# First group's root behind image 20 with ten scales in the gate stage, the router's product for four images at once, and the third norm's squares on ScalarE

## The chip, the cores and the metric

The kernel runs on all 8 cores of one Trainium2 chip, each for its own four images of the output and without talking to the others. The metric is the device time of the slowest core in microseconds (us). A core has TensorE for matrix products (PE in the profile, with the loading of weights as PEld), VectorE (DVE), ScalarE (ACT), GpSimd (POOL) and SyncE (SP), which issues most DMA transfers.

## The reference

A batch of 32 images goes through a patch embedding and four residual blocks; an image has T = 1025 tokens of D = 64 channels. The recurrence of the third block runs over the images, so each core carries a stream of 32 through the first three blocks and puts out four of them. Cut to what the change touches:

```python
h = embed(x)                                            # + class token
h = h + attn0(layernorm(h))                             # gate stage: silu(h @ wg) @ wo + bias
z = layernorm(h)
weights = z @ wr + br                                   # router, one number a token
idx = top_k(weights, 512)[:, :511]                      # tokens that go through the MLP
y = (gelu(z[idx] @ w1 + b1) @ w2 + b2) * weights[idx]
h = h + (z + scatter(y))                                # processed + x, added to the stream
h = h + rnn(layernorm(h))                               # h_t = tanh(x_t @ w_x + h_(t-1) @ w_h + b)
h = h + transformer(rmsnorm(h))                         # attention and eight experts
```

The group norm of `attn0` works on groups of one channel, so the gate's recurrence drops out and its bias alone is left, folded into the weights.

## The kernel before

The whole stream of a core lies in SBUF: `HC[128, 32, 2, 257]` holds 32 images with the channels of two quarters of the tokens on the partitions (64 x 2) and 257 tokens a column block, `XN` the normed copy in the same form, `R` the four images that the core itself puts out. Four PSUM tiles `S[0]` to `S[3]` of 128x2x512 are handed from stage to stage. The stages of `front_phase` follow each other for all 32 images, one image a step; the order of each engine is written out by hand and semaphores tie them (`pe.wait_ge(split[n], ...)`).

A norm (`n` = 0, 1, 2) goes in these steps. Squares of an image's `HC` into one of four slots `sq` (L236 on ScalarE, L242 on GpSimd); `sums` (L260), four images at once on TensorE, each on 32 columns of the array, into `S[3]`; `take` (L269) copies the sums of a group of 16 images to `rs[g]`, `root` (L274, L276) makes the reciprocal root by Ln and Exp; `cut3` (L285 to L291) cuts it on VectorE into three bf16 parts `thirds[g]`; `spread_it` (L314, or `mm2` at L97) picks the row of one image back over 128 partitions by a product; `scale` (L330) multiplies `HC` with it into `XN`. The images that a core puts out itself are centred anew from `R` (`centre_own`, L97, with `copy_own`, L342).

*Gate stage.* Per image TensorE makes `gate` (L423), ScalarE the silu (L639), TensorE `gated_out` (L431), VectorE the addition to the stream (`add_y`, L754); GpSimd squares the new stream for norm 1. Images 11 to 31 get their norm-0 scale in the first 21 steps. After the silu of image `ROOT_AT` = 26 ScalarE loads the Ln and Exp table, makes the root of the first group and loads the silu table back; VectorE then cuts it.

*Scale stage.* TensorE runs through 32 spreads of norm 1, after the third of them the last sums, and between them (`PAIRS_AT`) 16 `router_pair` (L491: two images at once, each 64 columns of the array, weights `wr`) that gather the router's sums in `S[3]`, and one `router_root` (L501) that puts the roots in the same rows. VectorE makes the 32 scales, with the cutting of the second group behind the seventh. GpSimd adds each scaled image to the stream (L720), 32 of them, each behind its scale and its router pair.

*MLP with top-k.* TensorE's step i has four `widen` turns (u, L529, into `S[0]` and `S[1]`, each awaiting the gelu two turns back) and four `narrow` turns (y, L545, into `S[2]`) of the image before, in the order u0 u1 y0 u2 y1 y2 u3 y3. ScalarE's step has four gelus (L667) and the output activation to `XN` (L679), which frees `S[2]`. Beside it VectorE finds the 511 largest weights of each image by 31 steps of bisection on the bits (L803 to L836): each counts on VectorE and sums the counts by a tiny product (`top_total`, L358), placed in TensorE's order every 3.5 turns from the eighth on. The weights then go through `sel_rows` in DRAM and come back by DMA, one row over 64 partitions, into four buffers `sel`; VectorE multiplies (`weigh`, L843) and adds to the stream (`end`, L849). From step 20 on (`CENTRE_AT`, `SUM_AT`, `SQUARE_AT`) the squares of norm 2 run too, the even images on GpSimd and the odd ones on ScalarE, four last ones behind the MLP on ScalarE, with the sums on TensorE after some steps. Then the recurrence starts.

The first lines of the top-k are the ones quoted:

```python
then(v.tensor_copy(u, S[3][:, 1, 0:CH]))                                   # L803
then(v.tensor_tensor(wts[:], S[3][:, 0, 0:CH], u, ALU.mult))               # L804
then(v.tensor_tensor(wts[:], wts[:], br[:].broadcast_to([128, CH]), ALU.add))   # L805
```

## Time and profile before

| | us |
|---|---|
| median of three runs | 817.24 |
| lowest and highest | 816.67, 832.34 |
| profiled execution, device time | 815.05 |
| its slowest core (3), first to last instruction | 813.3 |
| its eight cores | 806.7 to 813.3 |
| busy on core 3: PE, PEld | 695.3, 391.2 |
| busy on core 3: DVE, ACT, POOL | 553.3, 396.0, 168.0 |

Busy time is a sum over stages with different limits, so it doesn't say what bounds any of them. In a line of the timeline the first number is the start on the span's scale, the second the time that it covers, "xN" the number of instructions merged in it, and the brackets the idle time of that engine before it with what ended it. TensorE's f32 products count several records each.

### The profile page before, as it was taken

How to read it: one execution, taken by the hardware profiler on the slowest of the kernel's cores; microseconds unless marked ns; L12 is line 12 of the kernel's file. 1: busy time of each engine (PE TensorE's matmuls, PEld its weight loads, DVE VectorE, ACT ScalarE, POOL GpSimd, SP SyncE). 2: the span in 40 equal slices, each digit the busy share in tenths (PEclk: the TensorE clock that was granted, in tenths of full speed). 3: DMA queues.
4: the chain of work that ended last, by engine and by line, in shares of the span. 5: the costliest groups of instructions: out<-in, count | busy, mean ns of one | idle time of the engine just before them, and what ended most of it. 6: DMA issues, size and time to landing. Idle time of an engine off the chain costs nothing. (4 is left out here: it accounts for less than half of the span.)

```text
span 813.3 us, 20210 instructions; the slowest of 8 cores (806.7 to 813.3 us)
## 1 busy us (share of the span) xinstructions
PE 695.3 (85%) x8414; PEld 391.2 (48%) x8414; DVE 553.3 (68%) x1031; ACT 396.0 (49%) x671; POOL 168.0 (21%) x140
## 2 busy tenths in 40 slices
PE   5998886958999999696584699899989779999997
PEld 3654442625665555253463344444444345555554
DVE  1466765796553974554477788788873658988886
ACT  2344335115777787677542145554446644333332
POOL 0000553891000342000434511121113210000000
PEclk9898999978999999799887799999999989999999
DMA  8540000000002540000508304030000000000000
GB/s 191 125 120 1 2 2 1 2 1 2 2 2 84 177 141 28 1 2 1 189 30 148 59 10 51 10 53 1 2 1 1 1 2 3 15 3 15 2 16 15
DMA packets 18682, 30.69 MB, mean 38 GB/s; under 512 B 6078, under 2 KB 7872, under 8 KB 18464
## 3 DMA queue, kind: packets, MB, share of 16 engines
q1 hardware_dynamic: 18016, 28.35, 14.7%
q8 instruction: 67, 1.10, 0.6%
q10 hardware_dynamic: 576, 1.05, 0.3%
q14 instruction: 23, 0.19, 0.1%
HBM read 25.78 MB, written 3.55 MB: 36 GB/s over the span
## 5 line engine op out<-in xcount | busy, mean ns | idle before, releaser
L1647 DVE TENSOR_REDUCE mx<-pair 114x1 f32<-114x456 f32 (+3 forms) x188 | 108.2, 607 | 26.0 <-PE pair L1489 13.5
L1628 ACT ACTIVATE prob<-pair 128x684 f32<-128x684 f32 (+5 forms) x144 | 82.0, 595 | 82.4 <-PE pair L1538 60.1
L667 ACT ACTIVATE gelu_out<-front_ps,b 128x514 f32<-128x514 f32 x128 | 85.0, 691 | 65.9 <-PE front_ps L529 39.8
L1768 PE MATMUL pair<-HN,ex_w 64*64 64x257 f32 x1408 | 99.9, 397 | 0.9 <-ACT sq L1854 0.5
L1854 ACT ACTIVATE sq<-pair 128x514 f32<-128x514 f32 x88 | 52.8, 600 | 94.5 <-PE pair L1768 94.5
L242 POOL TENSOR_TENSOR sq<-HC 128x514 f32<-128x514 f32 x42 | 50.7, 1228 | 218.8 <-ACT HC L342 167.2
L1486 PE MATMUL pair<-k_stack,q_stack 96*114 96x456 bf16 (+3 forms) x240 | 75.1, 348 | 12.9 <-DVE mx L1647 7.1
L529 PE MATMUL front_ps<-XN,w 64*64 64x257 f32 x1024 | 83.6, 404 | 0.5 <-DVE XN L330 0.5
L1885 DVE TENSOR_TENSOR ex_hu<-sq,pair 128x514 f32<-128x514 f32 x88 | 60.6, 688 | 14.6 <-PE pair L1768 9.6
L1768 PEld LDWEIGHTS pair<-HN,ex_w 64*64 64x64 f32 x1408 | 48.0, 136 | 43.0 <-DVE ex_hu L1885 29.2
L545 PE MATMUL front_ps<-gelu_out,w2c 64*64 64x257 f32 x896 | 66.5, 384 | 0.2
L1535 PE MATMUL pair<-q_stack,k_stack 98*128 98x342 bf16 (+8 forms) x288 | 60.3, 281 | 5.9 <-ACT prob L1628 3.1
L1897 DVE TENSOR_TENSOR ex_hu<-ex_hu,pair 128x514 f32<-128x514 f32 x88 | 60.8, 691 | 6.3 <-PE pair L1768 3.2
L1787 PE MATMUL pair<-ex_hu,ex_w 64*64 64x257 f32 x704 | 55.4, 383 | 5.6 <-DVE ex_out L1874 5.4
L1486 PEld LDWEIGHTS pair<-k_stack,q_stack 96*114 96x114 bf16 x240 | 32.0, 138 | 50.4 <-DVE mx L1647 37.7
L330 DVE TENSOR_TENSOR XN<-HC,front_ps 128x514 f32<-128x514 f32 x64 | 42.0, 686 | 19.6 <-PE front_ps L97 9.9
L529 PEld LDWEIGHTS front_ps<-XN,w 64*64 64x64 f32 x1024 | 36.6, 136 | 26.6 <-ACT gelu_out L667 17.8
L1552 PE MATMUL pair<-prob,v 128*32 128x342 f32 (+8 forms) x576 | 47.2, 400 | 0.0
L1746 POOL TENSOR_TENSOR lden<-two,lden 128x342 f32<-128x342 f32 x12 | 10.9, 912 | 156.8 <-DVE lden L1711 156.8
L236 ACT ACTIVATE sq<-HC 128x514 f32<-128x514 f32 x54 | 31.3, 626 | 24.3 <-PE front_ps L260 23.7
L545 PEld LDWEIGHTS front_ps<-gelu_out,w2c 64*64 64x64 f32 x896 | 32.1, 132 | 17.8 <-ACT XN L679 6.6
L1535 PEld LDWEIGHTS pair<-q_stack,k_stack 98*128 98x128 bf16 (+1 forms) x288 | 26.7, 102 | 25.2 <-ACT prob L1628 9.7
(228 smaller groups left out, 1264.7 us busy)
## 6 DMA issues: line engine op xcount, KB each, us to landing
gelu_out<-in_patches SPq DMA_DIRECT2D x16, 393.5 KB
silu_sel_hid<-sel_rows SPq DMA_DIRECT2D x32, 128.5 KB, 3.5
sel<-sel_rows SPq DMA_DIRECT2D x32, 128.5 KB, 3.5
q_stack<-parts_d SPq DMA_DIRECT2D x24, 128.5 KB, 4.6
parts_d<-part SPq DMA_DIRECT2D x12, 192.8 KB, 6.7
k_stack<-parts_d SPq DMA_DIRECT2D x24, 64.2 KB, 4.8
ex_w<-in_ex_w SPq DMA_DIRECT2D x2, 704.0 KB, 5.2
out<-ex_out ACTq DMA_DIRECT2D x4, 257.0 KB, 2.7
```

Source lines behind the costliest of these rows:

```text
L529: last = nc.tensor.matmul(S[n % 2][rows(z), h, 0:CH], w1[rows(h), 128 * m + 64 * z:128 * m + 64 * z + 64], XN[rows(h), i, q, :], start=Tru ...
L545: last = nc.tensor.matmul(S[2][rows(h), q, 0:CH], (w2 if own(x) else w2c)[rows(z), m, :], gelu_out[rows(z), x % 2, m, q, h, :], start=turn ...
L667: nc.scalar.activation(gelu_out[:, i % 2, m, q, :, :], S[(4 * i + k) % 2][:, :, 0:CH], ACT.Gelu_apprx_tanh, bias=b1[:, m:m + 1]).then_inc( ...
L1486: last = nc.tensor.matmul(to, Q[g][0:HD * NT, h, TB * t:TB * t + TB], K[g][0:HD * NT, h // 2, s:s + w], start=True, stop=not edge)
L1535: last = nc.tensor.matmul(slot[0:m, z, 0:w], K[i % 3][:, kv, SB * s:SB * s + m], Q[i % 3][:, 2 * kv + z, t0:t0 + w], start=True, stop=not ...
L1628: nc.scalar.activation(prob[(u // 2) % 3][0:m, 2 * kv:2 * kv + 2, 0:w], ps[n % 2][0:m, :, 0:w], ACT.Exp, scale=0.25).then_inc(expd, 1)
L1647: nc.vector.tensor_reduce(out, places[(NU * x + n) % len(places)][0:TB, 0:nh * w].rearrange("p (h n) -> p h n", h=nh), axis=AX.X, op=ALU.m ...
L1768: last = nc.tensor.matmul(out[64 * c:64 * c + 64, h, 0:CH], w[64 * h:64 * h + k, 128 * t + 64 * c:128 * t + 64 * c + 64], x[64 * h:64 * h ...
L1787: last = nc.tensor.matmul(yp[64 * h:64 * h + 64, q, 0:CH], w2[64 * z:64 * z + 64, t, :], hu[2 * (tile % 3) + q][64 * z:64 * z + 64, h, :], ...
L1854: nc.scalar.activation(sl[n % 2][:], gp[:, :, 0:CH], ACT.Silu).then_inc(silu_done, 1)
L1885: nc.vector.tensor_tensor(buf[:], sl[n % 2][:], up[:, :, 0:CH], ALU.mult).then_inc(gated, 1)
L1897: nc.vector.tensor_tensor(buf[:], buf[:], wp[:, :, 0:CH], ALU.mult).then_inc(weighted, 1)
```

## The change

The root of norm 1's first group goes from behind image 26 to behind image 20 (`HALF`), together with the copy of its sums. Steps 22 to 31 of the gate stage then carry the first ten spreads and scales of norm 1 (`EARLY_SCALES`), and the sums of norm 1 are issued in two halves in successive steps. In the scale stage TensorE goes by the list `BETWEEN` ("w" a router product, "s" a spread, "v" the last sums, "r" the router's roots); `router_four` treats four images at once, on 32 columns each, and gathers in `S[2]`. The cutting of the second group comes behind scale 15. Three small set-up instructions of VectorE move into the gate stage.

GpSimd makes only the first 17 additions to the stream (`NXP`); VectorE makes the other 15 behind the top-k, ahead of the weighing. The top-k's bias addition and its sign product become one fused instruction each that also applies a row of limits in place of masking by memsets; four DMAs of 32 rows take the place of eight of 16, and the host lays out `wr`, `own_row`, `same`, `before` and the new `limit` accordingly. The MLP's turns go u0 u1 y0 y1 u2 u3 y2 y3. The 28 squares of norm 2 that lie in the MLP are all on ScalarE, from step 23 to step 32, with the centring at step 22 and the sums from step 24.

```diff
-CENTRE_AT = 20
-SUM_AT = [21, 23, 24, 26, 28, 30, 31]
-SQUARE_AT = {21: (1, 3), 22: (5,), 23: (7,), 24: (9, 11), 25: (13,), 26: (15,), 27: (17,), 28: (19,), 29: (21,), 30: (23,),
-             31: (25, 27)}
-PAIRS_AT = {4: 2, 7: 2, 9: 4, 12: 2, 15: 2, 18: 2, 21: 2}
-ROW_ROOT_AT = 9
+CENTRE_AT = 22
+SUM_AT = [24, 25, 27, 28, 30, 31, 32]
+SQUARE_AT = {23: (0, 1), 24: (2, 3), 25: (4, 5, 6, 7), 26: (8, 9), 27: (10, 11), 28: (12, 13, 14, 15), 29: (16, 17), 30: (18, 19),
+             31: (20, 21, 22, 23), 32: (24, 25, 26, 27)}
+HALF = GROUP + 4
+EARLY_SCALES = B - HALF - 2
+BETWEEN = (("w", 2), ("s", 2), ("v", 1), ("w", 2), ("s", 4), ("w", 2), ("r", 1), ("s", 3), ("w", 1), ("s", 3), ("w", 1), ("s", 10))
...
+NXP = 17
...
-TOP_END = 2 + 6 + 1 + 3 * BITS - 1 + 1 + 2 + 5 + 2 + 2
+TOP_END = 2 + 6 + 1 + 3 * BITS - 1 + 1 + 2 + 5
...
+        def x_is_added(eng, i):
+            if i < NXP:
+                eng.wait_ge(x_added, i + 1)
+            else:
+                eng.wait_ge(x_added_late, i - NXP + 1)
...
-        def sums(pe, k, n):
-            if n == 2:
-                pe.wait_ge(squared[n], min(2 * k + 2, LATE[n] // 2))
-                pe.wait_ge(squared_late[n], 2 * k + 2 if TILES_ * k < LATE[n] else LATE[n] // 2 + TILES_)
+        def sums(pe, k, n, halves=range(2)):
+            if 0 not in halves:
+                pass
+            elif n == 2:
+                pe.wait_ge(squared_late[n], TILES_ * k + TILES_)
...
-            for q in range(2):
+            for q in halves:
...
-            last.then_inc(summed[n], 1)
+            if 1 in halves:
+                last.then_inc(summed[n], 1)
...
         def spread_slot(m, n):
-            if n == 2 and m < LEAD:
+            if n == 2 and m < LEAD or n == 1 and m < EARLY_SCALES:
...
-            return S[(2, m % 3, 2 + m % 2)[n]], (1, 3, 2)[n]
+            if n == 1 and m < GROUP:
+                return S[m % 2], 2
+            if n == 1:
+                return S[(0, 1, 3)[(m - GROUP) % 3]], 2 if m < GROUP + 3 else 3
+            return S[(2, 0, 2 + m % 2)[n]], (1, 3, 2)[n]
...
-            if n == 1 or m < B - LAG + AHEAD:
+            elif n == 1:
+                pe.wait_ge(normed[0], B)
+            if n == 1 and m == GROUP + 2:
+                pe.wait_ge(var_taken[1], 2)
+            if (EARLY_SCALES <= m if n == 1 else m < B - LAG + AHEAD):
...
-                to = sel_rows.rearrange("(i z) c n -> z c i n", z=2)
-                for z in range(2):
-                    for piece in range(4):
-                        p = 64 * z + 16 * (piece ^ 1)
-                        sp.dma_start(to[z, piece], wts[p:p + 16, :]).then_inc(sel_out, 16)
-                sp.wait_ge(sel_out, 16 * 8)
+                to = sel_rows.rearrange("(i j) c n -> j c i n", j=TILES_)
+                for j in range(TILES_):
+                    sp.dma_start(to[j], wts[32 * j:32 * j + 32, :]).then_inc(sel_out, 16)
+                sp.wait_ge(sel_out, 16 * TILES_)
...
-                        sums(pe, (r - 7) // 4, 1)
+                        sums(pe, (r - 7) // 4, 1, [0])
+                    if r % 4 == 0 and r >= 8:
+                        sums(pe, (r - 8) // 4, 1, [1])
+                    if HALF + 2 <= r < B:
+                        spread_it(pe, r - HALF - 2, 1, r - HALF - 2)
...
-                def router_pair(j):
+                def router_four(k):
...
-                        at = 31 - 16 * (1 - q) - j
-                        for z in range(2):
-                            last = nc.tensor.matmul(S[3][rows(z), 0, 0:CH], wr[:, at:at + 64], HC[:, 2 * j + z, q, :],
-                                                    start=j == 0 and q == 0, stop=j == B // 2 - 1 and q == 1)
-                    last.then_inc(w_pairs, 1)
+                        at = 15 - 8 * q - k
+                        for j in range(TILES_):
+                            last = nc.tensor.matmul(S[2][32 * j:32 * j + 32, 0, 0:CH], wr[:, at:at + 32], HC[:, TILES_ * k + j, q, :],
+                                                    start=k == 0 and q == 0, stop=k == B // TILES_ - 1 and q == 1)
+                    last.then_inc(w_fours, 1)
...
-                            at = 24 - 8 * g - 16 * (1 - q)
-                            last = nc.tensor.matmul(S[3][:, 1, 0:CH], own_row[:, at:at + 128], rs[g][:, q, :],
+                            at = 12 - 4 * g - 8 * q
+                            last = nc.tensor.matmul(S[2][:, 1, 0:CH], own_row[:, at:at + 128], rs[g][:, q, :],
...
-                j = 0
-                for i in range(B):
-                    spread_it(pe, i, 1, i)
-                    if i == 2:
-                        sums(pe, B // TILES_ - 1, 1)
-                    for _ in range(PAIRS_AT.get(i, 0)):
-                        if j == 0:
-                            pe.wait_ge(in3, 16 * len(third))
-                            pe.wait_ge(var_taken[1], 2)
-                        router_pair(j)
-                        j += 1
-                    if i == ROW_ROOT_AT:
-                        router_root()
+                pe.wait_ge(in3, 16 * len(third))
+                pe.wait_ge(normed[1], EARLY_SCALES)
+                four, m = 0, EARLY_SCALES
+                for kind, count_ in BETWEEN:
+                    for _ in range(count_):
+                        if kind == "w":
+                            router_four(four)
+                            four += 1
+                        elif kind == "s":
+                            spread_it(pe, m, 1, m)
+                            m += 1
+                        elif kind == "v":
+                            sums(pe, B // TILES_ - 1, 1)
+                        else:
+                            router_root()
+                assert four == B // TILES_ and m == B
...
-                        pe.wait_ge(normed[1], B - 1 + n)
+                        pe.wait_ge(normed[1], B)
...
                 def narrow(x, turn):
-                    m, cross = turn // 2, turn in (1, 2)
+                    m, cross = (0, 1, 1, 0)[turn], turn // 2
...
-                    if turn % 2:
-                        pe.wait_ge(down, 4 * x + turn)
-                    else:
-                        pe.wait_ge(gelu_done, 4 * x + turn + 2)
+                    elif turn == 0:
+                        pe.wait_ge(top, 2)
+                    if turn == 2:
+                        pe.wait_ge(down, 4 * x + 2)
+                    elif turn < 2:
+                        pe.wait_ge(gelu_done, 4 * x + 2 * turn + 2)
...
                 for i in range(B + 1):
-                    for at, (kind, k) in enumerate((("u", 0), ("u", 1), ("y", 0), ("u", 2), ("y", 1), ("y", 2), ("u", 3), ("y", 3))):
+                    for at, (kind, k) in enumerate((("u", 0), ("u", 1), ("y", 0), ("y", 1), ("u", 2), ("u", 3), ("y", 2), ("y", 3))):
...
-                    if r == GROUP + 4:
+                    if r == HALF:
...
-                    if r == ROOT_AT:
...
-                            if 1 <= k <= len(SQUARE_AT.get(i, ())):
-                                square(act, SQUARE_AT[i][k - 1], 2)
+                        if k < len(SQUARE_AT.get(i, ())):
+                            square(act, SQUARE_AT[i][k], 2)
...
-                        act.wait_ge(x_added, x + 1)
+                        x_is_added(act, x)
...
-                for i in range(B):
+                for i in range(NXP):
...
-                    pool.wait_ge(w_pairs, i // 2 + 1)
+                    pool.wait_ge(w_fours, i // TILES_ + 1)
...
-                for r in range(0, LATE[2], 2):
-                    square_early(pool, r, 2)
...
-                    if i == ROOT_AT:
+                    if i == HALF + 1:
+                        dve.wait_ge(in3, 16 * len(third))
...
-                dve.wait_ge(in3, 16 * len(third))
...
-                for i in range(B):
+                    if HALF + 2 <= i < B:
+                        scale(dve, i - HALF - 2, 1, i - HALF - 2)
+                for i in range(EARLY_SCALES, B):
+                    if i == GROUP:
+                        cut3(dve, 1, 1)
...
-                    if i == WLAG:
-                        cut3(dve, 1, 1)
...
-                def mask_end(x):
-                    for z in range(2):
-                        nc.vector.memset(x[64 * z + 32:64 * z + 48, T - 3 * CH:CH], -HUGE).then_inc(top, 1)
-                        t[0] += 1
-                    dve.wait_ge(top, t[0])
...
-                dve.wait_ge(w_pairs, B // 2)
+                dve.wait_ge(w_fours, B // TILES_)
...
-                then(v.tensor_copy(u, S[3][:, 1, 0:CH]))
-                then(v.tensor_tensor(wts[:], S[3][:, 0, 0:CH], u, ALU.mult))
-                then(v.tensor_tensor(wts[:], wts[:], br[:].broadcast_to([128, CH]), ALU.add))
-                mask_end(wts)
+                then(v.tensor_copy(u, S[2][:, 1, 0:CH]))
+                then(v.tensor_tensor(wts[:], S[2][:, 0, 0:CH], u, ALU.mult))
+                then(v.scalar_tensor_tensor(wts[:], wts[:], br[:, 0:1], limit[:], ALU.add, ALU.min))
...
-                then(v.tensor_tensor(u, wts[:], sgn[:].broadcast_to([128, CH]), ALU.mult))
-                mask_end(u)
+                then(v.scalar_tensor_tensor(u, wts[:], sgn[:, 0:1], limit[:], ALU.mult, ALU.min))
...
+                for i in range(NXP, B):
+                    nc.vector.tensor_tensor(stream(i), stream(i), XN[:, i, :, :], ALU.add).then_inc(x_added_late, 1)
...
-                    dve.wait_ge(x_added, i + 1)
+                    x_is_added(dve, i)
```

## Rows read from the trace of the kernel before

**Rows 1.** Windows: length, busy us (instructions) by engine, PEclk, DMA share, GB/s.
```profile
165.00:170.00 5.00, 3.33 (x20) 1.29 (x18) 4.69 (x8) 0.00 (x0) 5.00 (x5) 0.93 0.00 0
170.00:175.00 5.00, 4.48 (x38) 1.61 (x40) 4.93 (x6) 2.16 (x4) 5.00 (x5) 0.50 0.00 0
...
140.70:170.90 30.20, 27.52 (x220) 15.78 (x220) 24.99 (x40) 5.34 (x7) 25.99 (x21) 0.97 0.00 1
170.90:325.90 155.00, 142.64 (x2312) 84.83 (x2312) 97.66 (x243) 109.78 (x180) 36.33 (x27) 0.95 0.19 57
```

**Rows 2.** Timeline (start, us, engine, line, operation), 150 to 192, all engines.
```profile
150.49 35.16 POOL L720 TENSOR_TENSOR HC<-HC,XN 128x514 f32<-128x514 f32 x28
...
171.78 0.43 DVE L804 TENSOR_TENSOR token_w<-front_ps,rstd 128x257 f32<-128x257 f32 x1
...
172.24 13.70 DVE L805 TENSOR_TENSOR token_w<-token_w,br 128x257 f32<-128x257 f32 x1
...
186.69 0.27 PE L358 MATMUL front_ps<-top_count,same_image 64*64 64x1 f32 x2 [10.76 <-DVE rstd L807]
...
191.93 0.68 ACT L679 ACTIVATE XN<-front_ps,b 128x514 f32<-128x514 f32 x1
```

**Rows 3.** Timeline, VectorE's additions of the gate stage around the root.
```profile
123.03 0.75 DVE L754 SCALAR_TENSOR_TENSOR HC<-front_ps,attn_bc,HC 128x514 f32<-128x514 f32 x1 [0.87 <-PE front_ps L431]
...
124.65 0.75 DVE L754 SCALAR_TENSOR_TENSOR HC<-front_ps,attn_bc,HC 128x514 f32<-128x514 f32 x1 [0.87 <-PE front_ps L431]
...
130.92 0.75 DVE L754 SCALAR_TENSOR_TENSOR HC<-front_ps,attn_bc,HC 128x514 f32<-128x514 f32 x1
...
136.72 0.75 DVE L754 SCALAR_TENSOR_TENSOR HC<-front_ps,attn_bc,HC 128x514 f32<-128x514 f32 x1 [0.87 <-PE front_ps L431]
```

**Rows 4.** Timeline of the scale stage, 139 to 160, all engines.
```profile
139.42 2.20 ACT L236 ACTIVATE sq<-HC 128x514 f32<-128x514 f32 x4 [1.67 <-PE front_ps L260]
...
141.67 1.08 PE L260 MATMUL front_ps<-sq,average 128*32 128x257 f32 x16
...
147.20 0.52 DVE L285 CAST rstd_part<-rstd 128x514 bf16<-128x514 f32 x1
...
150.86 1.65 DVE L291 SCALAR_TENSOR_TENSOR rstd_thirds<-rstd_part,less,rstd_rest 128x514 bf16<-128x514 bf16 x1
...
157.32 1.89 DVE L330 TENSOR_TENSOR XN<-HC,front_ps 128x514 f32<-128x514 f32 x3 [0.77 <-PE front_ps L97]
157.66 1.96 PE L491 MATMUL front_ps<-HC,wr 128*64 128x257 f32 x16
```

**Rows 5.** Timeline, VectorE: the cutting of the third norm, with GpSimd idle.
```profile
328.50 0.43 DVE L285 CAST rstd_part<-rstd 128x514 bf16<-128x514 f32 x1 [0.70 <-ACT rstd L276]
...
330.22 0.75 DVE L291 SCALAR_TENSOR_TENSOR rstd_thirds<-rstd_part,less,rstd_rest 128x514 bf16<-128x514 bf16 x1
```

**Rows 6.** Timeline, ScalarE: two MLP steps, the centring step, the last output.
```profile
260.33 0.68 ACT L679 ACTIVATE XN<-front_ps,b2c 128x514 f32<-128x514 f32 x1
260.90 1.27 ACT L667 ACTIVATE gelu_out<-front_ps,b 128x514 f32<-128x514 f32 x2
...
264.26 0.68 ACT L679 ACTIVATE XN<-front_ps,b2c 128x514 f32<-128x514 f32 x1
...
272.71 0.69 ACT L679 ACTIVATE XN<-front_ps,b2c 128x514 f32<-128x514 f32 x1
...
325.17 0.69 ACT L679 ACTIVATE XN<-front_ps,b2c 128x514 f32<-128x514 f32 x1 [2.72 <-PE front_ps L545]
```

**Rows 7.** Timeline, TensorE: a variance sum between two MLP steps.
```profile
284.56 0.61 PE L545 MATMUL front_ps<-gelu_out,w2c 64*64 64x257 f32 x8
285.10 1.08 PE L260 MATMUL front_ps<-sq,average 128*32 128x257 f32 x16
286.12 1.10 PE L529 MATMUL front_ps<-XN,w 64*64 64x257 f32 x16
```

**Rows 8.** Timeline, VectorE: the first weighing behind the top-k.
```profile
259.05 0.69 DVE L843 TENSOR_TENSOR XN<-XN,silu_sel_hid 128x514 f32<-128x514 f32 x1 [10.03 <-DMA silu_sel_hid<-sel_rows]
```

31 lines of the change are left out of this document (17 added, 14 removed).

## The prediction

> **What bounds the kernel now.** I read the spans of the cores first: they lie within 1%, so the slowest core, which the profile shows, can stand for all. Then the windows by stage [rows 1]. The front half is a row of stages, each waiting for the one ahead of it: embedding and first norm, gate stage (to 140.7), second norm's scales with the router's product (to 170.9), MLP beside the top-k (to 325.9), recurrence, and the back half. The change touches the second to fourth; what follows hangs on their end alone and shifts with it. TensorE is busy 27.5 of 30.2 us in the scale stage and 142.6 of 155.0 us in the MLP, so TensorE's order and VectorE's waits set the pace, not ScalarE (109.8 of 155).
>
> The timeline at the border of the two stages shows the largest single loss [rows 2]. The addition of the router's bias, `token_w + br` over 128x257, took 13.70 us, where its neighbours of that size take 0.43. It began while GpSimd ran 28 stream additions back to back (150.49 to 185.65, 1.26 us each) and ended 0.3 us after the last of them. The first counting product of the top-k stands eight turns into TensorE's MLP order and waits for it: TensorE idles 10.76 us to 186.69, ScalarE's first MLP output (XN of image 0) comes at 191.93, 21.1 us after the stage began.
>
> **The change, stage by stage.** I name E the end of the gate stage (140.7) and M the start of the MLP (170.9); X(n) is ScalarE's output activation at MLP step n.
>
> *Gate stage: 0.* The first group's root moves from image 26 to image 20. Its cost now: `HC` additions of VectorE start at 124.65, 130.92 and then 136.72 for what is four steps of about 1.7 us, so some 5 us are lost [rows 3]. The stall keeps its two table loads, Ln, Exp and four cutting instructions, and gains the copy of the sums; in exchange one more addition gets in before the cutting. I count 1 us gained. Each variance sum is cut in two halves, but a half still pays the change of array shape (a sum occupies TensorE 1.08 us and holds the next product back by 1.56 [rows 7]), so two halves cost 0.6 to 0.7 each on a path that has 0.3 us of slack per step: nothing gained. Ten spreads and ten scales join images 22 to 31. VectorE then has 0.75 + 0.69 us of work in a step of 1.62, which fits; TensorE, with a half sum in the same step, gets to about 1.95, which over ten images costs 0.7. The one against the other is 0, with 2 us either way. The three small set-up instructions of VectorE (0.6 us) move from E into the wait for the root, which hides them; without it they cost their 0.6.
>
> *E to M: 30.2 becomes 24.9, so -5.3.* VectorE makes 22 scales instead of 32; three take 1.89 us, 0.60 each [rows 4]. Now three scales wait for two router pairs (1.96 us of TensorE) and idle 0.77. A `router_four` has the shape of a variance sum, 8 products in 1.08 us [rows 4], 0.87 back to back; eight of them take 7 us where sixteen pairs took 15.7. By the new order: two fours to E+1.9, two spreads, the last sums at E+3.0 (its four squares, 2.20 us from about E-0.1, are done at E+2.1), two fours to E+5.8, four spreads; VectorE scales images 12 to 15 from E+6.2 to E+8.6. Then the cutting of the second group. Beside GpSimd's additions it takes 5.31 us now (147.20 to 152.51 [rows 4]), without them 2.47 [rows 5]. The 17 additions left to GpSimd run from about E+1.1 to E+24, so I take 5.3: E+13.9. TensorE has had its two fours and the root product by then. The sixteen last scales begin at E+14.35; 9.6 us of them, 0.65 us for the third (its slot waits for the scale before it) and 0.25 for the last four: E+24.9. With undisturbed cutting it is E+22.1; if the spreads keep today's idle of 0.77 per three scales, E+28.
>
> The cutting instructions each wait for about one GpSimd instruction (1.65 us against 0.75), the bias addition waited for eleven [rows 2, 4]. The Trainium skill (SBUF — State Buffer, section "Who interferes with whom") says that an instruction with two SBUF inputs and a GpSimd instruction that reads SBUF exclude each other for one whole instruction; by that rule each of the four would wait once, the trace of the cutting agrees with it, and the 13.70 us of the bias addition do not.
>
> *M to X(1): 21.1 becomes 9.1, so -12.0.* GpSimd has 17 additions: 17 x 1.26 = 21.4, plus 1.8 for what the cutting takes from it, ends at about E+24.3. The bias comes as one `scalar_tensor_tensor` with a row of limits at M+0.9 = E+25.8, after it; it is priced like L804's 0.43 to 0.75 of a fused instruction. The first count is then done before M+2.3, while TensorE reaches the product that wants it at M+3.9: no wait. From there the old trace needed 5.24 us to X(1) (186.69 to 191.93) with TensorE slow at first; the clock was 0.50 in 170 to 175 as well [rows 1], and TensorE is as idle ahead of M as before, so I keep this cost: 3.9 + 5.2 = 9.1. If GpSimd is late by t, t is added here. The narrow turn's new wait, `top` 2, is met at M+1.3.
>
> *X(1) to X(32): 133.2 becomes 132.0, so -1.2.* Here two edits pull against each other. A turn of TensorE (eight 64x64 products) is issued every 0.44 (two take 1.10, one 0.61 to 0.66 [rows 7]); a gelu takes 0.69, two 1.27, so 0.58 back to back [rows 6]. I write one step as a chain from X at 0, with 0.07 and 0.05 us for handing over to ScalarE and back. Old order (u0 u1 y0 u2 y1 y2 u3 y3): first gelu done 1.26, u2 1.31, y1, y2, u3 2.62, y3 3.05, last gelu begins 3.36, next X at 3.94. Measured: 3.93 (260.33 to 264.26 [rows 6]), so the chain holds; the two hand-overs are set so that it does. New order (u0 u1 y0 y1 u2 u3 y2 y3): y0 0.73, y1 1.17, u2 1.60, u3 2.04, y2, y3 2.91 done 3.58, X at 3.65. That is 0.28 less per step. The counting products add 0.13: 3.78.
>
> Against it, ScalarE gets all 28 squares ahead of the last four instead of 14, at 0.53 each (four take 2.20 [rows 4], with 0.1 of tail). Two squares in a step: u3 waits for the second gelu, 4.03. Four: ScalarE is full, 5.01. A sum ahead of the step puts 1.04 on top, 1.34 where its fourth square comes last. Steps 2 to 14: 13 x 3.78 = 49.1; 15 to 21: 7 x 3.65 = 25.6; 22 with the own images' centring: 8.4 (old 8.45 [rows 6]; the chain gives 8.43); steps 23 to 32 by their squares: 4.03, 4.03, 6.05, 5.37, 4.03, 6.05, 5.77, 4.03, 6.05, 3.46, together 48.9. Sum 132.0, where the old trace has 191.93 to 325.17, 133.2. For the steps 23 to 32 alone that is 5 us lost, given back by the earlier ones. Its bounds: without the 14 extra squares 125; if every extra square of 0.53 stood wholly on the path, and the new order gave nothing, 133.2 + 7.4 = 140.6.
>
> *Fifteen additions move to VectorE: 0.* They take 15 x 0.60 = 9 us behind the top-k. Today VectorE idles 10.03 us there for the rows of weights to come back, from 249.02 to 259.05 [rows 8], which covers them; ScalarE wants the first (image 17) at step 18's end, the top-k ends at step 16.3, 6 us earlier. Four DMAs of SyncE replace eight: at most a us within the same cover. Uncovered, all fifteen cost 9.
>
> *Behind:* the third norm's root, last squares and the recurrence keep their order: 0, one us either way.
>
> **Sum.** -5.3 - 12.0 - 1.2 = -18.5. The profiled execution took 815.05 us (span 813.3 and 1.75 around it); 815.05 - 18.5 = 796.5. The median of the timed runs, 817.24, is 2.2 above that execution, the lowest 1.6; I add 1.9: **798.4 us**.
>
> **Rivals.**
> *A, the late MLP costs more* (chance 0.15): the squares meet waits that the chain doesn't have, as the slot of the squares or a DVE that is behind; the middle of the bound above, +5 on mine: 803.4, with the ends 800 and 807. For it: a sum holds TensorE back by 1.56 today too [rows 7], and the full steps are the ones with sums. Against: ScalarE is idle 29% of the stage [rows 1].
> *B, the cutting of the second group waits for GpSimd's whole queue*, as the bias addition did (0.08). GpSimd then stops only for image 16, whose scale comes after the cutting, at about E+22.4; cutting to E+24, M at E+34.6: +9.7, 808.1. Against: four instructions of this kind got in after one addition each [rows 4].
> *C, the stall isn't GpSimd's* but belongs to the first reading of `token_w`, so stays (0.04): 798.4 + 12 = 810. The end 0.3 us after GpSimd's speaks against it.
> *D, slower:* TensorE's clock falls in steps 22 to 32 (0.04), because ScalarE makes TensorE wait about 1 us in each four-square step. At the lower level (1.2 GHz) a turn takes 0.87 instead of 0.44; steps 23 to 31 take 7.0 plus 2.0 per sum, together about 82 with the last, step 22 about 16: +33 and +7.6: 839. It decides from about half of these steps. The granted clock fell to 0.50 at 170, right behind a stretch in which TensorE had waited for a scale ahead of each spread (0.93 there [rows 1]), which speaks for it. Against: TensorE has nearly five turns' work of each full step still to do, and no such fall shows in the late steps of now, whose stage has 0.95 in the mean with the one stall in it.
> *E, more is gained* (0.10): undisturbed cutting (-2.8) and a gate stage 1.5 shorter: 794.
> *The forecast* (0.59), own range 793.5 to 802.5.
>
> **Chances.** Two per cent is 16.3 us (below 800.9; about what a measurement can tell here). Four fifths of the forecast's chance, E and a little of A lie below: 0.60. Slower by over 2%: D, 0.04. The rest 0.36. The range leaves out D, half of C and the ends of E: 791 to 809.
>
> **What the profile would show.** No VectorE instruction of `token_w` above 2 us, and GpSimd's 17 additions ended before the fused one starts; E to M near 25 us, with the cutting at 5.3 or 2.5; X every 3.65 us at steps 15 to 21, and 3.8 beside the top-k; 4.0, 5.4 and 6.0 in the last ten steps; fifteen additions inside VectorE's wait for the weights; clock at full to the end of the MLP. What makes me wrong first is the late MLP above 52 us for its ten steps, then a GpSimd that is not done at M.

## The result and the profile after

The changed kernel takes **798.29 us** (median of 4 runs, lowest 796.11); the kernel before, on the same chip, 816.95. One of the four runs took 848.89 us, with the cores of one half of the chip at a lower granted clock (about 0.81), and the ratios here are made without such runs. The ratio is 0.9771, with a 95% interval of 0.9744 to 0.9797: faster by 2.3%. Forecast were 798.4 us and a range of 791 to 809.

All eight cores carry the same stages, so I compare them stage by stage and write the means of the eight profiled cores. G is the stretch from VectorE's first addition of the gate stage to E; M is TensorE's first product of the MLP, as in the prediction. All in us.

| stretch | before | after | difference | forecast |
|---|---|---|---|---|
| start to the first addition of the gate stage | 71.9 | 70.4 | -1.5 | 0 (not touched; 68.3 to 76.0 among the cores) |
| G, the gate stage | 64.8 | 63.9 | -0.9 | 0 |
| E to M | 30.1 | 26.4 | -3.8 | -5.3 |
| M to X(1) | 21.2 | 9.0 | -12.2 | -12.0 |
| X(1) to X(32) | 133.3 | 133.2 | -0.1 | -1.2 |
| X(32) to the end | 488.4 | 488.0 | -0.4 | 0 |
| mean span of a core | 809.7 | 790.9 | -18.8 | -18.5 |

The slowest core is now core 7 (span 794.3, profiled run 796.11); the median lies 2.2 above that run.

First the timeline between the stages on core 7, TensorE, VectorE and ScalarE, where [rows 2] showed 13.70 us for one instruction. Columns: start, us, engine, line, operation, and the idle time before it with what ended it.

```profile
143.59 0.97 DVE L296 CAST rstd_part<-rstd 128x514 bf16<-128x514 f32 x1
144.59 1.64 DVE L298 SCALAR_TENSOR_TENSOR rstd_rest<-rstd_part,less,rstd 128x514 f32<-128x514 bf16 x1
...
147.69 1.64 DVE L302 SCALAR_TENSOR_TENSOR rstd_thirds<-rstd_part,less,rstd_rest 128x514 bf16<-128x514 bf16 x1
...
149.38 0.62 PE L97 MATMUL front_ps<-rstd_thirds,pick 128*128 128x257 bf16 x4 [2.63 <-DVE rstd_thirds L302]
...
150.92 1.91 PE L512 MATMUL front_ps<-HC,wr 128*32 128x257 f32 x16
...
153.42 1.89 DVE L349 TENSOR_TENSOR XN<-HC,front_ps 128x514 f32<-128x514 f32 x3 [1.70 <-PE front_ps L97]
...
155.71 6.09 DVE L349 TENSOR_TENSOR XN<-HC,front_ps 128x514 f32<-128x514 f32 x10 [0.40 <-PE front_ps L97]
...
162.64 0.49 DVE L823 SCALAR_TENSOR_TENSOR token_w<-token_w,br,limit 128x257 f32<-128x257 f32 x1
...
170.90 0.69 ACT L704 ACTIVATE XN<-front_ps,b 128x514 f32<-128x514 f32 x1
```

The timeline of GpSimd there, and then of VectorE behind the top-k, same columns:

```profile
136.77 5.03 POOL L745 TENSOR_TENSOR R<-R,XN 128x514 f32<-128x514 f32 x4 [3.99 <-PE front_ps L512]
141.76 17.33 POOL L745 TENSOR_TENSOR HC<-HC,XN 128x514 f32<-128x514 f32 x13
...
224.95 0.43 DVE L852 TENSOR_TENSOR token_w<-rstd_rest,token_w 128x257 f32<-128x257 f32 x1
225.41 9.15 DVE L862 TENSOR_TENSOR HC<-HC,XN 128x514 f32<-128x514 f32 x15
234.48 1.36 DVE L859 TENSOR_TENSOR XN<-XN,silu_sel_hid 128x514 f32<-128x514 f32 x2
```

GpSimd is done at 159.09, 3.5 us ahead of the bias instruction, which takes 0.49. The fifteen additions that VectorE took over run 225.41 to 234.48, and no wait for the weights is left in front of the weighing: they have filled the 10.03 us of [rows 8].

The windows over the same stretch, with the columns of [rows 1]:

```profile
147.00:150.00 3.00, 0.62 (x4) 0.31 (x4) 2.48 (x3) 0.00 (x0) 3.00 (x3) 1.00 0.00 0
150.00:153.00 3.00, 2.39 (x20) 0.91 (x21) 1.72 (x3) 0.00 (x0) 3.00 (x4) 0.67 0.00 0
153.00:156.00 3.00, 3.00 (x28) 1.51 (x26) 2.18 (x4) 0.00 (x0) 3.00 (x3) 0.76 0.00 0
161.80:165.00 3.20, 3.14 (x28) 1.45 (x32) 1.68 (x6) 1.38 (x2) 0.00 (x0) 0.50 0.03 8
165.00:168.00 3.00, 3.00 (x32) 1.78 (x30) 0.85 (x4) 2.07 (x3) 0.00 (x0) 0.50 0.00 0
171.00:200.00 29.00, 29.00 (x560) 22.26 (x556) 17.19 (x86) 23.65 (x38) 0.00 (x0) 1.00 0.01 3
243.00:304.00 61.00, 55.46 (x848) 30.30 (x840) 31.21 (x50) 51.55 (x89) 0.00 (x0) 1.00 0.34 105
```

During the last cutting TensorE has nothing to do for 2.63 us, until 149.38. The granted clock is still 1.00 in 147 to 150, then 0.67 in 150 to 153 and 0.76 in 153 to 156, and the next router product, x16, takes 1.91 us; before the hole two of them (x32) take 1.95 on this core. VectorE's scales wait for the spread behind it, 1.70 us. The clock is at half again when the MLP starts, and full from 171 to the end of the MLP.

The timeline of ScalarE, its outputs `XN` at steps 20 and 21, at the centring step 22, and at 23 to 26 and 32:

```profile
242.95 0.69 ACT L704 ACTIVATE XN<-front_ps,b2c 128x514 f32<-128x514 f32 x1
...
246.60 0.69 ACT L704 ACTIVATE XN<-front_ps,b2c 128x514 f32<-128x514 f32 x1
...
255.43 0.69 ACT L704 ACTIVATE XN<-front_ps,b2c 128x514 f32<-128x514 f32 x1 [0.46 <-PE front_ps L571]
...
259.45 0.69 ACT L704 ACTIVATE XN<-front_ps,b2c 128x514 f32<-128x514 f32 x1
...
263.47 0.69 ACT L704 ACTIVATE XN<-front_ps,b2c 128x514 f32<-128x514 f32 x1
...
269.46 0.71 ACT L704 ACTIVATE XN<-front_ps,b2c 128x514 f32<-128x514 f32 x1
...
274.82 0.69 ACT L704 ACTIVATE XN<-front_ps,b2c 128x514 f32<-128x514 f32 x1
...
304.15 0.69 ACT L704 ACTIVATE XN<-front_ps,b2c 128x514 f32<-128x514 f32 x1
```

The distances are 3.65 for a plain step, 8.83, then 4.02, 4.02, 5.99, 5.36. X(1) to X(22) takes 84.5 us (before 89.6), the last ten steps 48.7 (before 43.7). The centring lies in the first part in both. The two parts aren't quite alike, as the kernel before has its first variance sum at step 22 already, which costs it 0.9 there. What the turn order gives, the squares take back.

### The profile page after: what moved, and what is told of

Read it like the earlier page. It is cut to its first block and busy times, and to the rows that moved or that the text cites. A ratio compares the mean times of both kernels' runs of the same rounds, so it can differ in the third digit from the quotient of the medians.

```text
span 794.3 us, 20227 instructions; the slowest of 8 cores (786.6 to 794.3 us)
## 1 busy us (share of the span) xinstructions
PE 691.1 (87%) x8434; PEld 393.6 (50%) x8434; DVE 540.0 (68%) x1042; ACT 404.4 (51%) x685; POOL 127.3 (16%) x111
## 5 line engine op out<-in xcount | busy, mean ns | idle before, releaser
L692 ACT ACTIVATE gelu_out<-front_ps,b 128x514 f32<-128x514 f32 x128 | 83.2, 690 | 40.0 <-issue 20.8
L553 PE MATMUL front_ps<-XN,w 64*64 64x257 f32 x1024 | 76.4, 396 | 2.8 <-DVE XN L349 1.3
L1787 PEld LDWEIGHTS pair<-HN,ex_w 64*64 64x64 f32 x1408 | 47.7, 136 | 44.5 <-DVE ex_hu L1904 30.1
L571 PE MATMUL front_ps<-gelu_out,w2c 64*64 64x257 f32 x896 | 61.4, 383 | 0.1
L245 ACT ACTIVATE sq<-HC 128x514 f32<-128x514 f32 x68 | 39.9, 628 | 24.6 <-PE front_ps L270 23.9
L553 PEld LDWEIGHTS front_ps<-XN,w 64*64 64x64 f32 x1024 | 41.4, 136 | 20.3 <-ACT gelu_out L692 9.6
L1571 PE MATMUL pair<-prob,v 128*32 128x342 f32 (+8 forms) x576 | 49.4, 417 | 0.0
L251 POOL TENSOR_TENSOR sq<-HC 128x514 f32<-128x514 f32 x28 | 28.6, 1048 | 103.7 <-ACT HC L361 79.6
L1554 PEld LDWEIGHTS pair<-q_stack,k_stack 98*128 98x128 bf16 (+1 forms) x288 | 27.3, 105 | 24.9 <-ACT prob L1647 9.3
L1378 POOL MEMSET k_stack<- 2x2056 bf16 x3 | 5.4, 1806 | 206.9 <-POOLq L70 206.8
```

The lines of the kernel that those rows point to most:

```text
L553: last = nc.tensor.matmul(S[n % 2][rows(z), h, 0:CH], w1[rows(h), 128 * m + 64 * z:128 * m + 64 * z + 64], XN[rows(h), i, q, :], start=Tru ...
L571: last = nc.tensor.matmul(S[2][rows(h), q, 0:CH], (w2 if own(x) else w2c)[rows(z), m, :], gelu_out[rows(z), x % 2, m, q, h, :], start=turn ...
L692: nc.scalar.activation(gelu_out[:, i % 2, m, q, :, :], S[(4 * i + k) % 2][:, :, 0:CH], ACT.Gelu_apprx_tanh, bias=b1[:, m:m + 1]).then_inc( ...
L1554: last = nc.tensor.matmul(slot[0:m, z, 0:w], K[i % 3][:, kv, SB * s:SB * s + m], Q[i % 3][:, 2 * kv + z, t0:t0 + w], start=True, stop=not ...
L1571: last = nc.tensor.matmul(av[x][32 * h:32 * h + 32, t0 - TC * q:TC], v[0:m, s, 32 * h:32 * h + 32], prob[p % 3][0:m, h, 0:w], start=(s == ...
L1787: last = nc.tensor.matmul(out[64 * c:64 * c + 64, h, 0:CH], w[64 * h:64 * h + k, 128 * t + 64 * c:128 * t + 64 * c + 64], x[64 * h:64 * h ...
```

## The experiments

Times are medians of 4 runs unless said otherwise; ratios stand against the kernel before on the same chip (median of all its runs 816.6 to 816.8 there). The runs were spread over three chips, so between two experiments the ratios are the safer measure, and the lengths of the stages in the profiles safer still.

**Splitting the additions, alone.** In the kernel before, only `NXP = 17` and the fifteen additions on VectorE:

```diff
-                for i in range(B):
+                for i in range(NXP):
...
+                for i in range(NXP, B):
+                    nc.vector.tensor_tensor(stream(i), stream(i), XN[:, i, :, :], ALU.add).then_inc(x_added_late, 1)
```

> The kernel before with one edit alone: GpSimd makes 17 of the 32 stream additions, VectorE the other 15 behind the top-k; the bias stays a tensor_tensor with a broadcast operand. Theory (it is GpSimd's queue that holds the bias up, and the 15 additions hide in the wait for the weights): GpSimd ends about 3 us ahead of the bias, which takes 0.43 us; X(1) comes 9 to 9.5 us behind the start of the MLP instead of 20.5; time about 816.9 - 11.5 = 805.4 us. Rival 1 (the gain needs the fused form too): the bias stays above 10 us and the time at 816 us. Rival 2 (the additions on VectorE aren't covered): about 9 us of it come back, 814 us.

Measured: 803.39, ratio 0.9857 (0.9796 to 0.9918). The timeline of its slowest core, GpSimd, the old bias addition and X(1):

```profile
145.39 16.74 POOL L728 TENSOR_TENSOR HC<-HC,XN 128x514 f32<-128x514 f32 x13
167.15 0.43 DVE L813 TENSOR_TENSOR token_w<-token_w,br 128x257 f32<-128x257 f32 x1
174.20 0.69 ACT L687 ACTIVATE XN<-front_ps,b 128x514 f32<-128x514 f32 x1
```

M to X(1) is 7.5 to 8.9 us (mean 8.1 instead of 21.2), the old broadcast addition takes 0.43 on all cores, and E to M stays 30.1. So the stall goes with GpSimd's queue. This edit alone shortens the stage by 13.1 us, and the time by 11.7 by the ratio (6.7 to 16.7). The first reading of `token_w` was left as it was: rival C has fallen.

**Taking the split out of the change.** The changed kernel with GpSimd making all 32, once with the fused bias instruction, once with the old form of it behind the same queue:

```diff
-NXP = 17
+NXP = 32
```

> The changed kernel with all 32 stream additions left on GpSimd; the top-k's bias stays the fused scalar_tensor_tensor. Theory 1 (GpSimd's queue starves a two-input VectorE instruction, whatever its form): GpSimd runs on from 159 to about 178 us on the slowest core, the fused bias instruction that starts at 162.6 takes about 15.7 us instead of 0.49, TensorE waits some 12 us for the first count, time about 798.3 + 12 = 810 us. Rival 1 (only the form of the old instruction, a tensor_tensor with a broadcast operand, was starved; a fused one waits for one addition, as the cutting instructions do): it takes 1.0 to 1.8 us, and the two-input instructions of each bisection step wait once each while GpSimd runs, so about four steps fit where nine did: 3 to 8 us lost, time 801 to 806 us. Rival 2 (the stall had nothing to do with GpSimd): 798 us, the instruction stays at 0.5.

Fused: 808.52, 0.9884 (0.9829 to 0.9938). Neither all cores stall nor none: two of eight do. The timelines of cores 7, 5, 1 and 3 in turn:

```profile
139.73 35.74 POOL L745 TENSOR_TENSOR HC<-HC,XN 128x514 f32<-128x514 f32 x28
...
160.47 15.29 DVE L823 SCALAR_TENSOR_TENSOR token_w<-token_w,br,limit 128x257 f32<-128x257 f32 x1
...
140.35 36.21 POOL L745 TENSOR_TENSOR HC<-HC,XN 128x514 f32<-128x514 f32 x28
...
161.25 1.67 DVE L823 SCALAR_TENSOR_TENSOR token_w<-token_w,br,limit 128x257 f32<-128x257 f32 x1
...
161.29 0.49 DVE L823 SCALAR_TENSOR_TENSOR token_w<-token_w,br,limit 128x257 f32<-128x257 f32 x1
...
161.62 0.57 DVE L823 SCALAR_TENSOR_TENSOR token_w<-token_w,br,limit 128x257 f32<-128x257 f32 x1
```

Core 7's instruction ends 0.29 us after GpSimd's last addition (175.47), as in [rows 2]. Core 5 and three more are held over one whole addition beyond the one that is running. Cores 1 and 3 arrive with 0.19 and 0.28 us of the running one left and end 0.3 us after it: they wait for that one at most. The six cores that get in still lose 2.5 to 2.8 us of X(1) to X(22), where the top-k's small instructions now run beside GpSimd.

```diff
-                then(v.scalar_tensor_tensor(wts[:], wts[:], br[:, 0:1], limit[:], ALU.add, ALU.min))
+                then(v.tensor_tensor(wts[:], wts[:], br[:].broadcast_to([128, CH]), ALU.add))
+                then(v.tensor_tensor(wts[:], wts[:], limit[:], ALU.min))
```

> As the run with all 32 additions on GpSimd, but the bias is the old tensor_tensor with the broadcast operand, followed by a tensor_tensor that applies the limits. Theory 1 (starved in any form): the bias takes about 15.7 us, as the fused one does in the sister run, time about 810 us, the same as the sister run within 1 us. Rival 1 (form decides): the bias takes about 15.7 us here and 1 to 1.8 us in the sister run, time 808 to 811 us here, 3 to 8 us above the sister run. Rival 2: 0.5 us and 798 us.

805.78, 0.9844 (0.9792 to 0.9897). The old form now stalls on one core (core 3, 15.15 us) and takes 0.43 to 0.62 on the seven others; on core 1 the first cutting instruction stalls instead, 13.24 us (E to M 36.5 there). So the form of the bias instruction isn't what decides.

**The form, in the kernel before.** There the stall hit all cores, so I changed only the form: the bias, and the sign's product, with one wide input.

```diff
-                then(v.tensor_tensor(wts[:], wts[:], br[:].broadcast_to([128, CH]), ALU.add))
+                then(v.tensor_scalar(wts[:], wts[:], br[:, 0:1], None, ALU.add))
```

> The kernel before with the bias and the sign product as tensor_scalar instructions, which read one large operand from SBUF instead of two; GpSimd keeps all 32 additions. Theory (what starves is the second SBUF read, so an instruction with one gets through): the bias takes 0.4 to 0.5 us; the tiny two-input instructions of the first bisection steps run beside GpSimd's last 14 us and wait for an addition at times, 2 to 6 us lost; time about 807 to 811 us. Rival (an instruction with one input of this size is held up by GpSimd just the same): the bias takes 1.5 us or some 13.7 us; in the second case the time stays at 817.

816.3 (10 runs), 0.9995 (0.9957 to 1.0033). The timeline of its slowest core:

```profile
149.32 30.82 POOL L720 TENSOR_TENSOR HC<-HC,XN 128x514 f32<-128x514 f32 x25
...
166.74 13.56 DVE L805 TENSOR_SCALAR token_w<-token_w,br 128x257 f32<-128x257 f32 x1
```

13.53 to 13.58 on all eight cores. My theory, that the instruction is starved only for its second wide SBUF input, fell.

**The moment of arrival, in the kernel before.** Left of the running addition when the instruction starts were 1.12 to 1.16 us in the kernel before, 0.12 to 0.34 in the two kernels in which most cores got through. Copies of 0.43 us ahead of the bias move that moment.

```diff
+                then(v.tensor_copy(u, S[3][:, 1, 0:CH]))
```

> The kernel before with two more copies of the 128x257 row (0.46 us each) between L804 and the bias addition, whose form stays; nothing else changes. In the kernel before and in the one with tensor_scalar the bias met GpSimd with 1.12 to 1.16 us of an addition left, on all 16 cores seen, and waited for the whole queue; in the two runs with all additions on GpSimd in the changed kernel it met 0.12 to 0.34 us left and got in on 13 of 16 cores. Theory (where in an addition it arrives decides): here it arrives with about 0.25 us left and takes 0.4 to 1.7 us on most cores; cores that get in gain some 9 us, but the small two-input instructions of the first steps wait beside GpSimd: about 808 us if all get in, 816 if one slow core doesn't. Rival (in this kernel it always waits for the end of the queue): 12.7 us on all eight cores, 817 us.

> The same with one copy: the bias arrives with about 0.7 us of an addition left, between the two cases seen. Theory (it gets in wherever it arrives but for the first tenth of an addition): 0.9 to 1.2 us. Rival (only an arrival near the end gets in): about 13.2 us on all cores, 817 us. No value is known here; the run looks for where the border lies.

Two copies: 817.27 (11 runs), 0.9999 (0.9974 to 1.0023). One: 818.08 (8 runs), 0.9984 (0.9946 to 1.0022). The timeline of the slowest core with two:

```profile
148.97 35.14 POOL L720 TENSOR_TENSOR HC<-HC,XN 128x514 f32<-128x514 f32 x28
...
171.64 12.76 DVE L807 TENSOR_TENSOR token_w<-token_w,br 128x257 f32<-128x257 f32 x1
```

With 0.21 to 0.24 us left (two copies) and 0.67 to 0.71 (one) all eight cores stall, until 0.3 us after the queue's end. Within 0.1 us of the same moment six cores of eight had got through above. The moment alone doesn't decide either.

**The early root.** The changed kernel with the root back at image 26, so four early scales, and ten instead of four between the gate stage and the cutting (the copy of the sums stays at image 20):

```diff
-HALF = GROUP + 4
+HALF = B - 6
...
-("s", 4), ("w", 2), ("r", 1)
+("s", 10), ("w", 2), ("r", 1)
```

> The changed kernel with the first group's root back behind image 26, so four early scales instead of ten; the sums' copy stays behind image 20, and the scale stage has six more spreads and scales ahead of the cutting (s 10 for s 4 in the order list). Theory (each early scale is 0.60 us less in the scale stage and costs the gate stage next to nothing): the end of the gate stage to the start of the MLP takes about 29.5 us instead of 26.35, the gate stage 64 to 65: time 801 to 802 us. Rival A (the six scales fit into VectorE's waits of the scale stage, 4.4 us of them): 26.5 to 27.5 us and 799 us. Rival B (the gate stage gets the early scales' cost back): its length falls below 63.5, 798 us.

803.86, 0.9842 (0.9795 to 0.989). The gate stage takes 60.5 to 62.0, some 2.5 less than after. E to M is 28.6 on three cores and 35.7 to 36.0 on five. The timeline of core 1, one of the five:

```profile
138.55 14.83 POOL L746 TENSOR_TENSOR HC<-HC,XN 128x514 f32<-128x514 f32 x12
144.36 9.30 DVE L296 CAST rstd_part<-rstd 128x514 bf16<-128x514 f32 x1
...
157.19 1.28 POOL L746 TENSOR_TENSOR HC<-HC,XN 128x514 f32<-128x514 f32 x1 [3.81 <-DVE XN L349]
```

This is rival B, in another kernel. The cast waits until the twelve additions are over, eight of them with the one running, and GpSimd runs dry because image 16's scale is missing, which comes after the cutting. On the cores without the stall the gate stage gains what the scales lose: 61.9 + 28.6 on those three against 63.9 + 26.4, 90 us either way.

**Whole sums.** The changed kernel with each variance sum of the gate stage in one piece:

```diff
-                        sums(pe, (r - 7) // 4, 1, [0])
-                    if r % 4 == 0 and r >= 8:
-                        sums(pe, (r - 8) // 4, 1, [1])
+                        sums(pe, (r - 7) // 4, 1)
```

> The changed kernel with each variance sum of the gate stage issued whole, as before, instead of in two halves. The prediction counted the halves at nothing in the first twenty steps and at less than 0.5 us of cost saved in the later ones; the gate stage came out at 64.0 us where before took 65.0. Theory 1 (the halves gave that microsecond): 65 us here, time 799 to 799.5. Theory 2 (the earlier root gave it): 64.0 to 64.3 here, 798 to 798.5 us. A run of this size cannot settle it by the time; the length of the stage in the traces of eight cores can.

799.13, 0.978 (0.9749 to 0.9812), not to be told from the changed kernel by the time. The gate stage takes 64.0 to 65.4, about 1 us more: the halves give 1 us there where I had them at nothing. An addition of VectorE comes 2.43 us after the one before it where a whole sum lies between and 1.98 and 1.81 where the halves lie, against 1.62 in a plain step, so a whole sum costs 0.8 and its two halves 0.55. Most of that 1 us is lost again behind the gate stage: from the first addition to X(1) the seven cores without a stall take 99.5 in the mean, the changed kernel 99.2. Core 1 again waits at the first cutting instruction, 13.24 us, and its E to M is 36.0, which is the 9.7 us that rival B was priced at.

**The turn order.** The old order in the changed kernel, with the assignment of the `narrow` turns and the waits of `gelu_done` and `down` that go with it:

```diff
-for at, (kind, k) in enumerate((("u", 0), ("u", 1), ("y", 0), ("y", 1), ("u", 2), ("u", 3), ("y", 2), ("y", 3))):
+for at, (kind, k) in enumerate((("u", 0), ("u", 1), ("y", 0), ("u", 2), ("y", 1), ("y", 2), ("u", 3), ("y", 3))):
```

> The changed kernel with the MLP's turns in the order of before (u0 u1 y0 u2 y1 y2 u3 y3). By the chain of the prediction: 3.93 us per step at steps 15 to 21 instead of 3.65, about 4.05 beside the top-k instead of 3.84, the two-square steps unchanged at 3.95 to 4.0, X(1) to X(32) 136 to 137 us instead of 133.2: time about 801.8 us, 3.5 above the changed kernel. Rival (the order doesn't matter because ScalarE or the top-k paces the steps): 3.65 stays, 798 us.

801.21, 0.9812 (0.9775 to 0.9849); X(1) to X(32) 136.9. Plain steps take 3.93 again; the last ten steps are 0.5 us shorter than with the new order, the centring 0.4 (8.45), and all the rest of the loss lies in steps 2 to 21. The order gives 3.6 us of this stage.

**The squares.** The 14 even squares back on GpSimd, as before, the odd ones on ScalarE behind the second gelu (and the third, where there are two), where the changed kernel starts behind the first:

```diff
-SQUARE_AT = {23: (0, 1), 24: (2, 3), 25: (4, 5, 6, 7), 26: (8, 9), ...
+SQUARE_AT = {23: (1,), 24: (3,), 25: (5, 7), 26: (9,), ...
...
+                for r in range(0, LATE[2], 2):
+                    square_early(pool, r, 2)
```

> The changed kernel with the 14 even squares of the third norm back on GpSimd, one odd square per step on ScalarE (two at steps 25, 28, 31), behind the second gelu. By the chain: a step with one square is 3.65, with a sum ahead 4.7, with two squares and a sum 5.1; steps 23 to 32 take about 43 us instead of 48.7: time about 792.5 us. Rival A (GpSimd's squares come late through their slots or hold VectorE's weighing back by 0.85 each, and the sums wait for them): steps 23 to 32 at 46 us or more, time 795.5 to 798. Rival B (ScalarE's squares weren't on the path): no change, 798 us.

**792.56**, 0.9704 (0.9681 to 0.9727). X(1) to X(32) 126.4. The timeline of ScalarE on its slowest core, the outputs at steps 22 to 26 and 32:

```profile
255.51 0.69 ACT L704 ACTIVATE XN<-front_ps,b2c 128x514 f32<-128x514 f32 x1 [0.46 <-PE front_ps L571]
...
259.16 0.69 ACT L704 ACTIVATE XN<-front_ps,b2c 128x514 f32<-128x514 f32 x1
...
262.80 0.69 ACT L704 ACTIVATE XN<-front_ps,b2c 128x514 f32<-128x514 f32 x1
...
267.82 0.69 ACT L704 ACTIVATE XN<-front_ps,b2c 128x514 f32<-128x514 f32 x1
...
272.27 0.69 ACT L704 ACTIVATE XN<-front_ps,b2c 128x514 f32<-128x514 f32 x1
...
297.44 0.69 ACT L704 ACTIVATE XN<-front_ps,b2c 128x514 f32<-128x514 f32 x1 [1.07 <-PE front_ps L571]
```

3.65, 3.64, 5.02, 4.45: a square fits into a step for nothing, and a step with a sum costs 0.8 to 1.4 more, as in the kernel before. The last ten steps take 41.9 instead of 48.7. Moving the squares to ScalarE is the part of the change that costs: 6.8 us of the stage, 5.7 between the medians. The run takes back their number and their place behind the gelus together; which of the two counts for more is not shown.

**Fours first.** The last four router products in one piece ahead of the root product, so that all eight are done before the sixteen scales:

```diff
-("w", 2), ("r", 1), ("s", 3), ("w", 1), ("s", 3), ("w", 1), ("s", 10))
+("w", 4), ("r", 1), ("s", 16))
```

> The changed kernel with all eight router products ahead of the 16 last scales (w2 s2 v w2 s4 w4 r s16 in the order list). Theory (TensorE idles 2.6 us behind the root product, its clock falls, and the router product that it then makes between the scales takes 1.91 us and costs VectorE 1.70 and 0.40 us of waiting): the two waits go, the end of the gate stage to the start of the MLP takes 24.3 us instead of 26.35; time about 796.3 us. Rival A (the slow clock is then met by the spreads, or GpSimd's additions, now nearer the bias, hold it up): 26 us and 798 us or, on some cores, above 805. Rival B (the wait only moves behind the cutting): 798 us.

795.74, 0.9762 (0.9709 to 0.9814). E to M 24.1 instead of 26.4. The timeline of its slowest core:

```profile
141.61 3.68 PE L512 MATMUL front_ps<-HC,wr 128*32 128x257 f32 x64
...
148.15 0.62 PE L97 MATMUL front_ps<-rstd_thirds,pick 128*128 128x257 bf16 x4 [0.92 <-DVE rstd_thirds L302]
148.58 9.70 DVE L349 TENSOR_TENSOR XN<-HC,front_ps 128x514 f32<-128x514 f32 x16 [0.49 <-PE front_ps L97]
```

Its windows there and behind:

```profile
148.15:151.00 2.85, 1.97 (x12) 0.88 (x12) 2.42 (x4) 0.00 (x0) 2.85 (x3) 1.00 0.00 0
151.00:158.30 7.30, 5.23 (x21) 1.33 (x20) 7.30 (x14) 0.00 (x0) 6.85 (x6) 0.65 0.00 0
```

The sixteen scales run without one wait, and TensorE's hole behind the cutting is 0.92 us instead of 2.63. The clock falls here too, but only where nothing but short spreads is left, and VectorE sets the pace (7.30 of 7.30). Its own time lies 2.6 us below that of the changed kernel, by the ratios only 0.7, within the intervals of both: the time doesn't show the gain. The 2.2 us of the stage are there on every core.

**Both of the last two edits.**

> The changed kernel with both edits: 14 even squares on GpSimd, and all eight router products ahead of the 16 last scales. The first gave 792.6 us (0.9704 of before). If the two add: another 2 us less, about 790.6 us, 0.968 of before. If they share a cause: 792.6.

**789.36** (787.6 to 791.03), 0.9677 (0.9626 to 0.9728): the fastest of all, E to M 24.1 and X(1) to X(32) 126.4. The two gains add up in the stages.

## Why the prediction held, and where it didn't

**The stall and the split** (M to X(1), -12.0): right in place, size and the part that GpSimd's queue plays. Measured -12.2; GpSimd's 17 end at E+23.6 where I had E+24.3, and the split alone gives 13.1 us. The 9.1 us to X(1) at half clock are measured as 9.04 on core 7. With the split alone the granted clock was 1.00 throughout on core 4, which took 7.50 for the same piece, and 0.50 for only 3.4 us on core 6, which took 8.43. What I said of the cause is too narrow: "four instructions of this kind got in after one addition each" was my ground to give rival B 0.08. The cutting did so in the changed kernel's profile (0.97 for the cast, 1.38 to 1.64 for the three others) and stalled in three of its near relatives, on one to five cores. By these, B was likelier than I had it; no core of the changed kernel shows it in the execution profiled.

**E to M** (-5.3): the cutting is over at E+13.9 and the first of the sixteen scales starts at E+14.35, both as forecast. The step that failed is "9.6 us of them, 0.65 us for the third (its slot waits for the scale before it) and 0.25 for the last four": 10.5 us, measured 12.0. I priced a four between the scales at full clock. TensorE stands idle for the cutting, its clock falls, the four takes 1.91 and the scales wait 1.70 and 0.40. This is 1.45 of the miss, and the whole of it: 24.9 was forecast and 26.4 measured.

**The gate stage** (0): measured -0.9, within the 2 us left to it, but not for my reasons. One step was wrong: "two halves cost 0.6 to 0.7 each on a path that has 0.3 us of slack per step: nothing gained"; the halves give 1 us. Its 1.56 us for what a sum holds back runs from the start of the turn before and contains that turn. A second was the sum for the earlier root and its six further scales, 0.7 of cost against 1 gained: against the run with the root at image 26 they cost 2.5 together. A third thing I didn't see. In the kernel before, the cutting of the first group runs beside GpSimd's squares; in the changed kernel GpSimd is idle there (before, core 3; then after, core 7):

```profile
127.41 2.52 POOL L242 TENSOR_TENSOR sq<-HC 128x514 f32<-128x514 f32 x2 [2.87 <-PE front_ps L260]
127.61 1.41 DVE L287 SCALAR_TENSOR_TENSOR rstd_rest<-rstd_part,less,rstd 128x514 f32<-128x514 bf16 x1
129.06 1.15 DVE L289 CAST rstd_part<-rstd_rest 128x514 bf16<-128x514 f32 x1
...
113.75 0.75 DVE L298 SCALAR_TENSOR_TENSOR rstd_rest<-rstd_part,less,rstd 128x514 f32<-128x514 bf16 x1
```

The four instructions take 3.85 us there before and 2.46 after. That the total comes near 0 is luck: these pieces lie on both sides of it, and they don't add up to -0.9 exactly.

**X(1) to X(32)** (-1.2): measured -0.1. The chain gave 3.65 for the plain step, measured 3.65; the last ten steps 48.9, measured 48.7; 4.03, 4.03, 6.05, 5.37 for 4.02, 4.02, 5.99, 5.36. Missed is "The counting products add 0.13: 3.78": the 14 steps from X(1) to X(15) take 53.8 where my figures make 52.8, and "22 with the own images' centring: 8.4", 8.83. That the squares would lose 5 us and the order give them back was right in the sum; taken singly, the order is worth 3.6 us beside the 28 squares and the squares cost 6.8 with the new order. The two aren't independent, since from the kernel before to the one with both the new order and the old share of squares the stage falls by 6.9.

**The fifteen additions and the DMAs** (0): right, 9.15 us within the 10.03.

**The total.** The stages the change touches give -16.9 us where I summed -18.5. That the median came within 0.1 us of the forecast is luck: a start that is 1.5 us shorter, which no edit touches, and an end that is 0.4 shorter make up for the miss. Of the rivals, A fell (48.7 us for the late steps, not 53.9), C fell with the split alone, D fell (clock 1.00 throughout 171 to 304); B is real but did not show in the changed kernel's profile; E's undisturbed cutting did not come (5.7 us for the four).

**Open.** Why a VectorE instruction gets in after the running GpSimd addition or one more on one core and after eight to thirteen on another. The form, the count of wide inputs and the moment of arrival were tried and don't settle it; all eight cores agree in the kernel before and disagree in its relatives.

## What to carry to other kernels

Let a queue of back-to-back GpSimd instructions end before a VectorE instruction on the critical path has to read SBUF beside it: the price is either a microsecond or the whole rest of the queue. Breaking the queue with a semaphore was not tried, but in three runs it ran dry for want of a scale, and the held cast ended with it. When a step is a chain over two engines, write it down turn by turn; here that gave the plain steps and the last ten within 0.1 us each, and missed the centring step by 0.4. It also shows which edits cost: work that "another engine has idle time for" must fit into each step, not into the stage's mean. Put TensorE's independent products into the hole ahead of a chain of short products, not between its links, where they met a fallen clock here.

## What the runs showed of the hardware

- A VectorE instruction can be held for the whole of GpSimd's queue: 12.8 to 15.3 us at the bias (10 to 12 whole additions of 1.26), 9.3 and 13.24 at a cast of 128x514 from f32 to bf16. Each ended 0.15 to 0.3 us after the last addition queued. It hit `tensor_tensor`, `scalar_tensor_tensor`, `tensor_scalar` and a cast alike. In the same program, on the same chip, the same instruction took 1.67 us on four other cores and 0.49 and 0.57 on two.
- The Trainium skill (SBUF — State Buffer, section "Who interferes with whom") has whichever of the two engines issues first hold the shared ports for the whole instruction. The two cores that ended 0.3 us after the addition that was running agree with it. The 1.67 us of four others, one whole addition longer, do not quite, and the 15.15 and 15.29 us, twelve additions longer, do not at all.
- TensorE's mean granted clock was 1.00 in 147 to 150, in which a stretch of 2.63 us without work ended, and 0.67 in the 3 us after; a router four took 1.91 us there, where two took 1.95 at full clock. At the start of the MLP it was 0.50, with 3.10 us busy of the 6.10 ahead of it, and 1.00 from 171 on.
